# The turn of the row maxima at full width, and three copies per stage moved from ScalarE to VectorE

## The chip, the cores and the metric

The kernel runs on the 8 cores of one Trainium2 chip. Each core works on a sequence of its own (512 tokens of 128 features) with all the weights; the cores don't talk to each other. The metric is device microseconds of the slowest core. Engines by the profile's names: PE is TensorE, PEld its weight load, ACT ScalarE, DVE VectorE, POOL GpSimd, SP the engine that issues most transfers.

## What is computed

A "macaron" block: half a feed-forward, attention, half a feed-forward. The feed-forward here is a small cell network whose cells are attentions of their own, and it is this part that the change touches.

```
def _L0_ffn_ref(inputs, ...):
    nodes = {-1: inputs}
    for c in range(6):
        q = ew[c, 0] * (nodes[in_q] @ We[eq] + be[eq])
        k = ew[c, 1] * (nodes[in_k] @ We[ek] + be[ek])
        v = ew[c, 2] * (nodes[in_v] @ We[ev] + be[ev])
        o = _mha(q, k, v, Wq[c], Wk[c], Wv[c], Wo[c])      # 8 heads of 16, softmax(q k^T / 4) v
        nodes[c] = act_w[c] * o + q
    return _layernorm(nodes[5], ln_g, ln_b)

x = x + 0.5 * _L0_ffn_ref(_layernorm(x), ...)
x = x + _L0_attn_ref(_layernorm(x), ...)                   # 16 heads of 64, rotary, causal
x = x + 0.5 * _L0_ffn_ref(_layernorm(x), ...)
```

The factors of the query and key weights are large (64), so the scores are, and the row maximum has to be taken off exactly before the exponential.

## The kernel before, in words

The program is `macaron`: `ffn` as ffn1, `attention`, `ffn` as ffn2. Every engine's instruction list is written out by hand, with semaphores between the engines; nothing is reordered by a compiler.

In `ffn` a cell's 512 queries go in 4 row blocks of 128 (R = 4), one **stage** each, 24 stages per block of the network (6 cells x 4). A stage has 4 **slots** of two heads, so there are N = 96 slots per ffn. All engines walk through the same positions p = 0, 1, 2, ...; at position p:

- PE computes the scores of slot p, one head at a time (`scores`, L422, 128 queries against 512 keys, rows of 96 since queries and keys are held as products of bf16 parts), into two banks.
- DVE takes the negated row maxima of each (`maxima`, L662). POOL splits each into two bf16 parts (`split`, L795 and L799) in `neg_parts`, 128 queries by 4 columns.
- PE turns these with an identity (`turn`, L430, slot p-2) so that they lie along a row: 4 rows of 128, at partitions 96 to 99 of a bank, and ACT places them as extra rows of the queries (`place_neg`, L583).
- PE computes the shifted scores, keys by queries, with the maxima taken off by these rows (`shifted`, L442, slot p-3, two banks k = 0 and 1), ACT takes the exponential of each (`exp`, L575).
- After four heads PE multiplies with the values (`mix`, L455, 32 matmuls, 32 columns of the array for each head, sums of the exponentials included). The result is copied (`mixed_out`, L590), turned by PE ("tokens", L467), divided by the sums on DVE (L671, L674), turned back once per stage ("heads", L474), copied (L596) and multiplied into the node (L481, L483), which ACT writes (L599).

Within one position the order on each engine is

```
PE:  scores(p,0), jobs, shifted(p-3,0), scores(p,1), turn(p-2), shifted(p-3,1), jobs, mix
ACT: jobs, exp(p-3,0), jobs, place_neg(p-2), exp(p-3,1), mixed_out, jobs
DVE: maxima(p,0), jobs, maxima(p,1), jobs
```

`schedule` puts the jobs at fixed thirds of positions. The waits that matter: `scores` waits for the maxima of two heads before (its bank), `shifted(n,0)` for `place_neg(n)` and for the exp that reads its bank, `shifted(n,1)` for exp(n-1,1), `mix` for the exps of its four heads and the copy of the mix before. The tokens, heads and node products share one bank ("work"): L481 waits until the heads are copied out of it.

In the stage's slots, counted from the first after a mix: the first holds the "tokens" of the second group of heads; the second the "heads" and, at its end, a mix; the third the node product and the other "tokens"; the fourth the query projection of a later stage and, at its end, a mix. Four stages per ffn, at the start of cells 3 to 6, also hold the values projection (L499) in the first slot; four hold the keys projection of the next cell (L493) in the second slot, with ACT's first part of it (L611) and DVE's rest (L686), for cells 3 to 6 (a fifth, for cell 2, falls ahead of the first heads). In ffn1 four stages also fold weights (`Fold`).

Of the kernel before, what the change touches and what calls it, by code (L numbers as in the profile page):

```python
# [14 lines left out]
BF16 = mybir.dt.bfloat16  # L15
# [5 lines left out]
P = 128  # L21
# [110 lines left out]
class Shared:  # L132


    def __init__(self, nc, ctx):
# [13 lines left out]
        self.eps = sb("eps", [P, 2])  # L149
        self.touched = sb("touched", [P, 1])  # L150
# [135 lines left out]
def ffn(nc, name, sh, x_in=None, x_out=None, vectors=None, cells=None, load_ahead=None):  # L286
# [4 lines left out]
    with ExitStack() as ctx:  # L291
# [14 lines left out]
        neg_parts = [sb(f"neg_parts{p}", [P, CS, 2, HU], BF16) for p in range(4)]  # L306
# [20 lines left out]

        neg_rows = neg_bank[SHIFT_AT:SHIFT_AT + SHIFT_ROWS, 0, 0:RB]
# [75 lines left out]
        def _(pe):  # L404
# [20 lines left out]
            def turn(n):  # L425

                pe.wait_ge(neg_split, n + 1)
                wait(pe, neg_placed, n)
                for q in range(CS):
                    mm = pe.matmul(neg_rows[:, q * P:(q + 1) * P],  # L430
                                   neg_parts[n % 4][:, q, :, :].rearrange("p a h -> p (a h)"), sh.ident_h[:, :],
                                   start=True, stop=True)
                mm.then_inc(neg_turned, 1)
# [132 lines left out]
        def _(act):  # L566
# [20 lines left out]
            def mixed_out(g):  # L587
                act.wait_ge(mix_done, g + 1)
                wait(act, mix_turned, g - 1)
                act.activation(mixed[g % 2][:, :], mix_out, ACT.Copy).then_inc(mixed_ready, 1)  # L590

            def job(kind, i):
                if kind == "heads":
                    act.wait_ge(heads_turned, i + 1)
                    wait(act, node_product, i)
                    act.activation(heads_out[:, :], work, ACT.Copy).then_inc(heads_ready, 1)  # L596
                elif kind == "node":
# [40 lines left out]
            for p in range(POSITIONS):  # L638
                for j in jobs[p][0]:
                    job(*j)  # L640
                if 0 <= p - EXP_LAG < N:
                    exp(p - EXP_LAG, 0)
                for j in jobs[p][1]:
                    job(*j)
                if 0 <= p - TURN_LAG < N:
                    place_neg(p - TURN_LAG)
                if 0 <= p - EXP_LAG < N:
                    exp(p - EXP_LAG, 1)
                for g in mixes[p]:
                    mixed_out(g)  # L650
                for j in jobs[p][2]:
                    job(*j)

        @block.vector
        def _(dve):
# [8 lines left out]

            def job(kind, i):
                if kind == "tokens":
# [9 lines left out]
                                      op=ALU.mult).then_inc(divided, 1)  # L676
                elif kind == "q":
# [98 lines left out]
            for p in range(POSITIONS):  # L776
                if p < N:
                    maxima(p, 0)
                for j in jobs[p][0]:
                    job(*j)  # L780
                if p < N:
                    maxima(p, 1)
                for j in jobs[p][1]:
                    job(*j)
                for j in jobs[p][2]:
                    job(*j)

        @block.gpsimd
        def _(pool):
            def split(n):  # L790

                m, parts = neg_max[n % 4], neg_parts[n % 4]
                pool.wait_ge(max_done, 2 * n + 2)
                wait(pool, neg_turned, n - 3)
                pool.tensor_tensor(out=parts[:, :, 0, :], in0=m[:, :].rearrange("p (q h) -> p q h", q=CS),  # L795
                                   in1=sh.zero[:, 0:2].rearrange("p (q h) -> p q h", q=CS), op=ALU.add)\
                    .then_inc(neg_step, 1)
                pool.wait_ge(neg_step, n + 1)
                pool.tensor_tensor(out=parts[:, :, 1, :], in0=m[:, :].rearrange("p (q h) -> p q h", q=CS),  # L799
                                   in1=parts[:, :, 0, :], op=ALU.subtract).then_inc(neg_split, 1)  # L800
# [21 lines left out]
            if fold is not None:  # L822
# [21 lines left out]
                pool.wait_ge(const_zeroed, SHIFT_ROWS + 3 + R)  # L844
                for p in range(2):
# [561 lines left out]
```

## Time and profile before

| | |
|---|---|
| median of 3 runs | 632.57 us (632.23 to 634.98) |
| profiled execution, its own time | 635.18 us |
| its span (slowest core, core 3) | 633.6 us; the others 623.5 to 629.6 |
| granted clock, core 3 / the others | 0.973 / 0.980 to 0.990 |
| PE busy | 576.3 us (91%), 6626 instructions |
| PEld busy | 372.2 us (59%) |
| ACT busy | 454.6 us (72%), 1052 instructions |
| DVE busy | 417.5 us (66%), 898 instructions |
| POOL busy | 191.1 us (30%), 553 instructions |

The span runs from the first to the last instruction of a core; the time of the execution is 1.6 us more. PE's busy share includes the pipelined ends of its matmuls: rows of successive matmuls overlap, so the distance between two starts tells what a matmul costs and the duration does not. The attention between the two feed-forwards (some 135 us) isn't touched.

### The profile page before, as it was taken

What the parts mean: (1) busy time and instruction counts of PE and PEld (TensorE: products, weight loads), DVE (VectorE), ACT (ScalarE), POOL (GpSimd) and SP (SyncE); (2) the same over time, 40 slices, a digit from 0 to 9 for tenths busy, and PEclk for the clock granted to TensorE, in tenths of its full rate; (3) what the DMA queues carried; (4) which work ended last, traced back from release to release, by engine and by line L of the source; (5) the groups of instructions that cost most, each with busy time, mean ns of one, the idle gap of its engine ahead of it and who ended that gap; (6) DMA issues with size and microseconds to landing.
All of it is one profiled execution on the core that took longest, in us unless ns stands there. A gap on an engine that the chain in (4) does not pass through costs nothing. (4 is left out here: it accounts for less than half of the span.)

```text
span 633.6 us, 22342 instructions; the slowest of 8 cores (623.5 to 633.6 us)
## 1 busy us (share of the span) xinstructions
PE 576.3 (91%) x6626; PEld 372.2 (59%) x6626; DVE 417.5 (66%) x898; ACT 454.6 (72%) x1052; POOL 191.1 (30%) x553
## 2 busy tenths in 40 slices
PE   4699989999999999797999888799899999999994
PEld 3467756666666666333556563356656676666663
DVE  4277757777767774548678743277667767677763
ACT  2367768888888888365577453088778888888884
POOL 5232232332423221055445100232322423242210
PEclk9889999999999999998999898799999999999997
DMA  3535450221313110021111000541301413131100
GB/s 92 68 87 105 165 131 19 49 53 29 74 24 73 25 28 2 2 53 48 35 47 46 10 1 13 64 75 28 71 22 26 75 23 74 28 77 28 24 6 19
DMA packets 57041, 30.44 MB, mean 48 GB/s; under 512 B 43744, under 2 KB 54112, under 8 KB 56800
## 3 DMA queue, kind: packets, MB, share of 16 engines
q1 hardware_dynamic: 55200, 28.62, 20.7%
q8 instruction: 61, 1.00, 0.7%
q10 hardware_dynamic: 1728, 0.39, 0.6%
q14 instruction: 52, 0.43, 0.3%
HBM read 6.18 MB, written 0.26 MB: 10 GB/s over the span
## 5 line engine op out<-in xcount | busy, mean ns | idle before, releaser
L662 DVE TENSOR_REDUCE ffn_neg_max<-ffn_score 128x1 f32<-128x512 f32 x384 | 256.1, 687 | 103.8 <-PE ffn_score L422 102.3
L575 ACT ACTIVATE ffn_probs<-ffn_shifted 128x512 f32<-128x512 f32 x384 | 229.1, 597 | 17.6 <-PE ffn_shifted L442 10.9
L422 PE MATMUL ffn_score<-keys,queries 96*128 96x512 bf16 x384 | 149.1, 388 | 7.0 <-DMA queries<-ffn_q_parts 6.2
L442 PE MATMUL ffn_shifted<-queries,keys 128*128 128x128 bf16 x1536 | 149.9, 220 | 5.9 <-ACT queries L583 2.4
L442 PEld LDWEIGHTS ffn_shifted<-queries,keys 128*128 128x128 bf16 x1536 | 97.0, 97 | 46.1 <-issue 22.7
L795 POOL TENSOR_TENSOR ffn_neg_parts<-ffn_neg_max,zero 128x2 bf16<-128x2 f32 x192 | 37.4, 195 | 274.2 <-DVE ffn_neg_max L662 274.2
L455 PE MATMUL ffn_mix<-ffn_probs,values 128*32 128x128 f32 x3072 | 103.8, 275 | 2.6 <-ACT ffn_mixed L590 1.2
L455 PEld LDWEIGHTS ffn_mix<-ffn_probs,values 128*32 128x32 f32 x3072 | 79.0, 109 | 14.5 <-issue 8.2
L583 ACT ACTIVATE queries<-ffn_neg 4x256 bf16<-4x256 f32 x192 | 72.4, 377 | 7.3 <-PE ffn_neg L430 2.6
L422 PEld LDWEIGHTS ffn_score<-keys,queries 96*128 96x128 bf16 x384 | 37.8, 98 | 29.5 <-issue 26.8
L799 POOL TENSOR_TENSOR ffn_neg_parts<-ffn_neg_max,ffn_neg_parts 128x2 bf16<-128x2 f32 x192 | 37.4, 195 | 28.3 <-POOL ffn_neg_parts L795 1.3
L430 PEld LDWEIGHTS ffn_neg<-ident_h,ffn_neg_parts 128*4 128x4 bf16 x192 | 15.4, 80 | 50.8 <-issue 50.4
L430 PE MATMUL ffn_neg<-ident_h,ffn_neg_parts 128*4 128x128 bf16 x192 | 41.9, 218 | 0.0
L1305 DVE TENSOR_REDUCE a_neg_max<-a_score 128x2 f32<-128x256 f32 (+3 forms) x32 | 25.6, 821 | 21.8 <-PE a_score L1082 21.7
L1233 ACT ACTIVATE a_probs<-a_score,a_neg_max 128x128 f32<-128x128 f32 (+3 forms) x64 | 33.2, 536 | 7.4 <-DVE a_neg_max L1305 4.3
L590 ACT ACTIVATE ffn_mixed<-ffn_mix 128x128 f32<-128x128 f32 x96 | 26.5, 276 | 15.5 <-PE ffn_mix L455 13.5
L809 POOL TENSOR_TENSOR ffn_q_parts<-ffn_q_left,zero 128x128 bf16<-128x128 f32 x48 | 20.5, 427 | 51.0 <-DVE ffn_q_left L680 51.0
L674 DVE TENSOR_TENSOR ffn_tok_heads<-ffn_work,ffn_inv_sums 128x64 f32<-128x64 f32 x96 | 21.5, 224 | 16.5 <-DVE ffn_inv_sums L671 15.7
L123 PE MATMUL ffn_mix<-zero 128*128 128x512 bf16 x102 | 28.4, 410 | 3.1 <-DVE ffn_k_parts L771 1.9
L467 PE MATMUL ffn_work<-ident,ffn_mixed 128*128 128x128 f32 x96 | 27.0, 281 | 4.4 <-DVE ffn_tok_heads L674 2.2
L1078 PE MATMUL a_score<-a_k_rot,a_q_rot 64*128 64x128 f32 (+3 forms) x128 | 24.7, 483 | 6.1 <-ACT a_probs L1233 3.6
L599 ACT ACTIVATE ffn_nodes<-ffn_work,folded 128x128 f32<-128x128 f32 x48 | 17.7, 369 | 16.5 <-PE ffn_work L483 16.3
(151 smaller groups left out, 753.8 us busy)
## 6 DMA issues: line engine op xcount, KB each, us to landing
keys<-ffn_k_parts SPq DMA_DIRECT2D x72, 128.0 KB, 3.7
queries<-ffn_q_parts SPq DMA_DIRECT2D x276, 32.0 KB, 2.0
fold_given<-in_cells SPq DMA_DIRECT2D x6, 513.5 KB, 5.8
aw_weights<-in_attention_weights SPq DMA_DIRECT2D x1, 2048.0 KB, 10.1
a_q_swap<-a_q_raw SPq DMA_DIRECT2D x28, 64.0 KB, 2.0
a_k_swap<-a_k_raw SPq DMA_DIRECT2D x28, 64.0 KB, 2.0
aw_tables<-in_rope SPq DMA_DIRECT2D x1, 512.0 KB, 11.7
queries<-ffn_q_parts ACTq DMA_DIRECT2D x12, 32.0 KB, 5.2
```

Of the source, the lines that this page charges most:

```text
L123: pe.matmul(bank, sh.zero[:, 0:P], sh.zero[:, :], start=True, stop=True)
L422: pe.matmul(score_bank[:, item % SCORE_BANKS, :], queries[t % R][0:TERM_ROWS, h, q * P:(q + 1) * P], keys[c % 2][0:TERM_ROWS, h, :], start ...
L430: mm = pe.matmul(neg_rows[:, q * P:(q + 1) * P], neg_parts[n % 4][:, q, :, :].rearrange("p a h -> p (a h)"), sh.ident_h[:, :], start=True, ...
L442: mm = pe.matmul(shifted_bank[:, k, at * RB:(at + 1) * RB], keys[t // R % 2][:, h, j * P:(j + 1) * P], queries[t % R][:, h, :], start=True ...
L455: mm = pe.matmul(mix_out[32 * h:32 * h + 32, :], values[c % 2][:, j, GROUP * (g % GROUPS) + h, :], probs[g % CHAIN][:, h, j, :], start=(j ...
L467: mm = pe.transpose(work_bank[:, 0, q * P:(q + 1) * P], mixed[i % 2][:, q * P:(q + 1) * P], sh.ident[:, :])
L575: act.activation(probs[g % CHAIN][:, h, j:j + count, :].rearrange("p j q -> p (j q)"), shifted_bank[:, k, :], ACT.Exp).then_inc(exp_done, 1)
L583: act.activation(queries[t % R][SHIFT_AT:SHIFT_AT + SHIFT_ROWS, s * HU:(s + 1) * HU, :], neg_rows.unsqueeze(1).broadcast_to([SHIFT_ROWS, H ...
L662: dve.tensor_reduce(neg_max[n % 4][:, k:k + 1], score_bank[:, item % SCORE_BANKS, :], AX.X, ALU.max, negate=True).then_inc(max_done, 1)
L795: pool.tensor_tensor(out=parts[:, :, 0, :], in0=m[:, :].rearrange("p (q h) -> p q h", q=CS), in1=sh.zero[:, 0:2].rearrange("p (q h) -> p q ...
L799: pool.tensor_tensor(out=parts[:, :, 1, :], in0=m[:, :].rearrange("p (q h) -> p q h", q=CS), in1=parts[:, :, 0, :], op=ALU.subtract).then_ ...
L1233: last = act.activation(probs[par][:, a, P_AT[i]:P_AT[i] + (i + 1) * P], score_pair[(n + g) % 2][:, a, col:col + (i + 1) * P], ACT.Exp, bi ...
```

## The change

Three things.

1. The maxima are turned as a full 128x128 matrix. `neg_parts` is now one tile of 4 x 128 columns, shared by both feed-forwards and zeroed once by POOL at the start; `split` writes the same 4 columns, now columns 96 to 99 of it; `turn` is one matmul with 128 columns of weights that writes all 128 partitions of the bank. ACT reads the same 4 rows as before.
2. The copy of the mix (`mixed_out`) is made by DVE, at the end of the position, where it stands ahead of the next position's maxima.
3. The copy of the turned heads is made by DVE, where it stands in the jobs behind maxima(p,1).

```diff
+        self.neg_parts = sb("neg_parts", [P, 4, P], BF16)
...
-        neg_parts = [sb(f"neg_parts{p}", [P, CS, 2, HU], BF16) for p in range(4)]
+        neg_parts = [sh.neg_parts[:, p, :] for p in range(4)]
...
+        neg_turn = neg_bank[:, 0, 0:RB]
         neg_rows = neg_bank[SHIFT_AT:SHIFT_AT + SHIFT_ROWS, 0, 0:RB]
...
-                for q in range(CS):
-                    mm = pe.matmul(neg_rows[:, q * P:(q + 1) * P],
-                                   neg_parts[n % 4][:, q, :, :].rearrange("p a h -> p (a h)"), sh.ident_h[:, :],
-                                   start=True, stop=True)
-                mm.then_inc(neg_turned, 1)
+                pe.matmul(neg_turn, neg_parts[n % 4], sh.ident_h[:, :], start=True, stop=True).then_inc(neg_turned, 1)
...
         # ACT
-            def mixed_out(g):
-                act.wait_ge(mix_done, g + 1)
-                wait(act, mix_turned, g - 1)
-                act.activation(mixed[g % 2][:, :], mix_out, ACT.Copy).then_inc(mixed_ready, 1)
-
             def job(kind, i):
-                if kind == "heads":
-                    act.wait_ge(heads_turned, i + 1)
-                    wait(act, node_product, i)
-                    act.activation(heads_out[:, :], work, ACT.Copy).then_inc(heads_ready, 1)
-                elif kind == "node":
+                if kind == "node":
...
-                for g in mixes[p]:
-                    mixed_out(g)
...
         # DVE
+            def mixed_out(g):
+                dve.wait_ge(mix_done, g + 1)
+                wait(dve, mix_turned, g - 1)
+                dve.tensor_copy(mixed[g % 2][:, :], mix_out).then_inc(mixed_ready, 1)
...
+                elif kind == "heads":
+                    dve.wait_ge(heads_turned, i + 1)
+                    wait(dve, node_product, i)
+                    dve.tensor_copy(heads_out[:, :], work).then_inc(heads_ready, 1)
...
                 for j in jobs[p][2]:
                     job(*j)
+                for g in mixes[p]:
+                    mixed_out(g)
...
         # POOL
-                m, parts = neg_max[n % 4], neg_parts[n % 4]
+                m = neg_max[n % 4][:, :]
+                parts = neg_parts[n % 4][:, SHIFT_AT:SHIFT_AT + SHIFT_ROWS].rearrange("q (a h) -> q a h", h=HU)
...
+                pool.memset(sh.neg_parts[:, :, :], 0.0).then_inc(const_zeroed, 1)
+                pool.wait_ge(const_zeroed, SHIFT_ROWS + 4 + R)
                 for p in range(2):
                     pool.memset(values[p][:, :, :, DH:], 1.0).then_inc(values_marked, 1)
```

How the change moves instructions: on DVE, the stage of ffn1 that holds the keys projection of a later cell, before:

```order
L671 RECIPROCAL ffn_inv_sums<-ffn_work 128x4
L674 TENSOR_TENSOR ffn_tok_heads<-ffn_work,ffn_inv_sums 128x64
L662 TENSOR_REDUCE ffn_neg_max<-ffn_score 128x1
L686 SCALAR_TENSOR_TENSOR ffn_k_left<-ffn_project,folded,ffn_k_parts 128x512
L662 TENSOR_REDUCE ffn_neg_max<-ffn_score 128x1 x3
L671 RECIPROCAL ffn_inv_sums<-ffn_work 128x4
```

and of the change, from the same reciprocal on:

```order
L663 RECIPROCAL ffn_inv_sums<-ffn_work 128x4
L666 TENSOR_TENSOR ffn_tok_heads<-ffn_work,ffn_inv_sums 128x64
L649 TENSOR_REDUCE ffn_neg_max<-ffn_score 128x1
L682 SCALAR_TENSOR_TENSOR ffn_k_left<-ffn_project,folded,ffn_k_parts 128x512
L649 TENSOR_REDUCE ffn_neg_max<-ffn_score 128x1
L672 COPY ffn_heads_out<-ffn_work 128x128
L655 COPY ffn_mixed<-ffn_mix 128x128
L649 TENSOR_REDUCE ffn_neg_max<-ffn_score 128x1 x2
L663 RECIPROCAL ffn_inv_sums<-ffn_work 128x4
```

The copies of the heads and of the mix come behind the second maxima of the slot, and so behind the keys' rest, and ahead of the two maxima of the next slot.

On ACT, an ordinary stage of ffn1 from its first slot to the fourth, before:

```order
L590 ACTIVATE ffn_mixed<-ffn_mix 128x128
L575 ACTIVATE ffn_probs<-ffn_shifted 128x512
L583 ACTIVATE queries<-ffn_neg 4x256
L575 ACTIVATE ffn_probs<-ffn_shifted 128x512 x2
L596 ACTIVATE ffn_heads_out<-ffn_work 128x128
L583 ACTIVATE queries<-ffn_neg 4x256
L575 ACTIVATE ffn_probs<-ffn_shifted 128x512
L590 ACTIVATE ffn_mixed<-ffn_mix 128x128
L599 ACTIVATE ffn_nodes<-ffn_work,folded 128x128
```

and of the change:

```order
L573 ACTIVATE ffn_probs<-ffn_shifted 128x512
L581 ACTIVATE queries<-ffn_neg 4x256
L573 ACTIVATE ffn_probs<-ffn_shifted 128x512 x2
L581 ACTIVATE queries<-ffn_neg 4x256
L573 ACTIVATE ffn_probs<-ffn_shifted 128x512
L588 ACTIVATE ffn_nodes<-ffn_work,folded 128x128
```

ACT's list keeps the exps, the placing of the maxima and the node, and loses the three copies between them. PE's list keeps its order.

## Rows read from the trace of the kernel before

**Rows 1.** Windows: one ordinary stage (us, then busy us of each engine, PEclk, DMA).

```profile
101.18:109.69 8.51, 8.27 (x122) 5.51 (x118) 6.16 (x13) 7.43 (x18) 2.36 (x10) 1.00 0.12 27
```

**Rows 2.** Waits: PE's weight load of the turned maxima.

```profile
PEld ffn_neg L430 <- issue: 50.4, 188, 0.8
```

**Rows 3.** Groups by form: ACT and DVE reading banks (busy us, mean ns, idle before).

```profile
L1245 ACT ACTIVATE a_probs_t<-a_turn 128x512 f32<-128x512 f32 x16 | 9.8, 615 | 2.0 <-PE a_turn L1095 2.0
...
L674 DVE TENSOR_TENSOR ffn_tok_heads<-ffn_work,ffn_inv_sums 128x64 f32<-128x64 f32 x96 | 21.5, 224 | 16.5 <-DVE ffn_inv_sums L671 15.7
...
L1323 DVE COPY a_probs_t<-a_turn 128x512 f32<-128x512 f32 x16 | 10.9, 682 | 5.9 <-PE a_turn L1095 5.9
```

**Rows 4.** Timeline: an ordinary stage, PE, ACT, DVE (start us, us, what).

```profile
101.18 0.39 PE L422 MATMUL ffn_score<-keys,queries 96*128 96x512 bf16 x1
101.40 0.39 PE L442 MATMUL ffn_shifted<-queries,keys 128*128 128x128 bf16 x4
101.63 0.38 PE L422 MATMUL ffn_score<-keys,queries 96*128 96x512 bf16 x1
101.67 1.29 DVE L662 TENSOR_REDUCE ffn_neg_max<-ffn_score 128x1 f32<-128x512 f32 x2 [0.66 <-PE ffn_score L422]
101.89 0.60 ACT L575 ACTIVATE ffn_probs<-ffn_shifted 128x512 f32<-128x512 f32 x1 [0.18 <-PE ffn_shifted L442]
101.94 0.22 PE L430 MATMUL ffn_neg<-ident_h,ffn_neg_parts 128*4 128x128 bf16 x1
102.09 0.40 PE L442 MATMUL ffn_shifted<-queries,keys 128*128 128x128 bf16 x4
...
102.51 0.38 PE L422 MATMUL ffn_score<-keys,queries 96*128 96x512 bf16 x1
102.51 0.38 ACT L583 ACTIVATE queries<-ffn_neg 4x256 bf16<-4x256 f32 x1
...
102.91 1.25 ACT L575 ACTIVATE ffn_probs<-ffn_shifted 128x512 f32<-128x512 f32 x2
...
103.03 0.38 PE L442 MATMUL ffn_shifted<-queries,keys 128*128 128x128 bf16 x4
...
103.40 1.29 DVE L662 TENSOR_REDUCE ffn_neg_max<-ffn_score 128x1 f32<-128x512 f32 x2
...
103.71 0.40 PE L442 MATMUL ffn_shifted<-queries,keys 128*128 128x128 bf16 x4
...
104.31 1.08 PE L455 MATMUL ffn_mix<-ffn_probs,values 128*32 128x128 f32 x32
...
105.33 0.39 PE L422 MATMUL ffn_score<-keys,queries 96*128 96x512 bf16 x1
...
107.66 0.38 PE L442 MATMUL ffn_shifted<-queries,keys 128*128 128x128 bf16 x4
```

**Rows 5.** Timeline: second slot of a stage with a values projection in ffn2.

```profile
479.96 0.39 PE L442 MATMUL ffn_shifted<-queries,keys 128*128 128x128 bf16 x4
...
481.09 1.08 PE L455 MATMUL ffn_mix<-ffn_probs,values 128*32 128x128 f32 x32
```

**Rows 6.** Timeline: second and third slot of a keys stage in ffn2.

```profile
490.04 0.75 DVE L686 SCALAR_TENSOR_TENSOR ffn_k_left<-ffn_project,folded,ffn_k_parts 128x512 f32<-128x512 f32 x1 [0.67 <-ACT ffn_k_parts L611]
...
490.71 1.49 DVE L662 TENSOR_REDUCE ffn_neg_max<-ffn_score 128x1 f32<-128x512 f32 x2
...
491.24 0.39 PE L481 MATMUL ffn_work<-ffn_nodes,folded 128*128 128x128 f32 x2
```

**Rows 7.** Timeline: the keys stage of cell 2 in ffn2, where no mix stands.

```profile
451.97 0.46 PE L481 MATMUL ffn_work<-ffn_nodes,folded 128*128 128x128 f32 x2 [0.39 <-ACT ffn_heads_out L596]
452.01 2.00 DVE L662 TENSOR_REDUCE ffn_neg_max<-ffn_score 128x1 f32<-128x512 f32 x3
```

**Rows 8.** Timeline: POOL at the start of ffn1.

```profile
2.77 0.52 POOL L832 MEMSET zero<- 128x512 bf16 x1
...
18.06 0.47 POOL L809 TENSOR_TENSOR ffn_q_parts<-ffn_q_left,zero 128x128 bf16<-128x128 f32 x1 [6.02 <-DVE ffn_q_left L680]
```

More of the change, by code:

```diff
@@ L790, in split @@
             def split(n):
-                m, parts = neg_max[n % 4], neg_parts[n % 4]
+                m = neg_max[n % 4][:, :]
+                parts = neg_parts[n % 4][:, SHIFT_AT:SHIFT_AT + SHIFT_ROWS].rearrange("q (a h) -> q a h", h=HU)
                 pool.wait_ge(max_done, 2 * n + 2)
                 wait(pool, neg_turned, n - 3)
-                pool.tensor_tensor(out=parts[:, :, 0, :], in0=m[:, :].rearrange("p (q h) -> p q h", q=CS),
-                                   in1=sh.zero[:, 0:2].rearrange("p (q h) -> p q h", q=CS), op=ALU.add)\
+                pool.tensor_tensor(out=parts[:, 0, :], in0=m, in1=sh.zero[:, 0:2], op=ALU.add)\
                     .then_inc(neg_step, 1)
                 pool.wait_ge(neg_step, n + 1)
-                pool.tensor_tensor(out=parts[:, :, 1, :], in0=m[:, :].rearrange("p (q h) -> p q h", q=CS),
-                                   in1=parts[:, :, 0, :], op=ALU.subtract).then_inc(neg_split, 1)
+                pool.tensor_tensor(out=parts[:, 1, :], in0=m, in1=parts[:, 0, :], op=ALU.subtract).then_inc(neg_split, 1)
             def job(kind, i):
```

## The prediction, made before the changed kernel was run

> **What bounds the kernel now.** I read the window of one ordinary stage first, then the timeline of the same stage, then the stages with a projection in them. In the window [rows 1] TensorE (PE) is busy 8.27 of 8.51 us, ScalarE (ACT) 7.43 and VectorE (DVE) 6.16, at a granted clock of 1.00. PE looks like the bound. The timeline says something finer [rows 4]. The matmul of the turned maxima (L430) starts 0.31 us after the scores ahead of it (101.63 to 101.94), though the scores before it let the next matmul go after 0.22 (101.18 to 101.40); and the shifted scores start 0.15 after it (102.09), though four 128-column matmuls make way for the next in 0.23 (101.40 to 101.63), one in 0.06. So a turn costs 0.46 with the scores ahead of it where 0.28 would do: 0.18 to 0.19 us are lost around it, and its weight load sat idle before it 188 times of 192, 50.4 us in all, with no releaser [rows 2].
>
> But PE also waits. At 103.03 the shifted scores of the second slot start 0.30 after they could (102.51 + 0.22), and exactly 0.14 after ACT's copy of the maxima ends (102.51 + 0.38). That is a loop: shifted scores 101.40, exp 101.89 (0.49 later), place 102.51 (0.62), shifted scores 103.03 (0.52): **1.63 us**, with no turn of the maxima in it, since the turn at 101.94 is done long before ACT comes to the place at 102.51. The second half of the stage closes the same loop at 107.66. So a stage is two loops on ACT, joined by a stretch on PE: shifted scores, scores, turn, shifted scores, mix.
>
> **The change, part by part.**
> *The turn at full width.* 192 turns lose their two gaps, 0.19 each. What of it counts in an ordinary stage? The first and third slot's turns lie inside the ACT loops: nothing. Those of the second and fourth stand between 103.03 and 103.71 (0.68). Without gaps PE would be there 0.50 after 103.03, but these shifted scores need their bank, read by ACT's second exp (the first of the two at 102.91, 0.60 long like that of 101.89): 102.91 + 0.60 + 0.14 = 103.65. So 0.06 counts, not 0.19, and as much in the second half of the stage: **0.12 us per ordinary stage**. Bounds: 0.06 if the mix is held by something else (it starts 0.15 after ACT's exp of 102.91 x2 ends, 104.16 to 104.31 [rows 4]; I know no semaphore for that, so I don't count it), and 0.76 if all four turns counted (4 x 0.19).
>
> In a stage with a values projection PE does 0.9 us more and doesn't wait for ACT: from its shifted scores at 479.96 to its mix at 481.09 there is no gap but the turn's [rows 5]. There the first two turns count in full and the last loop gives 0.06: 2 x 0.19 + 0.06 = **0.44**. There are 4 of these per block (cells 3 to 6).
>
> The Trainium skill (TensorEngine Tiling (Array Packing), Key Properties) says that a change of the tiling mode drains TensorE, not just a change of tile. The trace agrees with it: the gaps stand on both sides of a 128*4 matmul. By that rule alone the sum would be all 192 x 0.19 = 36 us; by the rows of ACT's loop it is a tenth of that.
>
> *The copies.* ACT loses 96 copies of the mix and 48 of the heads; DVE gets them. No row has DVE copying 128x128 out of a bank. Both engines copy the same turned tile of 128x512, ACT in 615 ns, DVE in 682 [rows 3]; the row nearest in size is L674, 64 columns out of a bank in 224 ns. Between the two a column costs (682 - 224) / 448 = 1.02 ns, so 128 columns take 224 + 65 = **0.29 us**; I calculate with 0.28, since L674 has a second operand. Bounds: 0.22 (L674) and 0.42 (half as much again). The Trainium skill (VectorE: DVE Perf Modes, Specifications) places ScalarE closer to PSUM and VectorE closer to SBUF, which speaks against this move; the row of 682 against 615 agrees. By it each copy costs some 0.07 more than on ACT, 10 us over the 144 copies if all lay on the path, against the nothing of my sum.
>
> For the mix I cost it at nothing. The copy now stands in DVE's queue ahead of the next slot's maxima. The mix of the second slot starts at 104.31 and takes 1.08; its result can be copied at about 105.49 to 105.77, and the next maxima can't start before their scores, 105.33 + 0.49 (101.18 to 101.67) = 105.82 [rows 4]. It fits by 0.05. If the copy took 0.42 the maxima would be 0.09 late, which is still covered: the scores that wait for them (102.51) stand 0.30 ahead of the place on which PE waits.
>
> For the heads the copy stands behind the slot's second maxima. In an ordinary stage these end at 104.69 (103.40 + 1.29), the copy at 104.97, and the node product, first behind the scores of 105.33 (105.55), needs it 0.14 before: covered by 0.44 [rows 4], and by some 0.35 once PE comes sooner. **Where a keys projection stands in the slot it isn't covered.** DVE there waits for ACT's part of the keys (L686, 490.04), then takes the maxima at 490.71, and only then the copy. Two maxima take 1.29 and each 0.69, so they overlap by 0.09: 490.71 + 0.69 - 0.09 + 0.28 + 0.14 = 491.73 for L481, which started at 491.24 [rows 6]. It comes 0.49 late; 0.06 of it comes back in the last loop: **0.43 lost**, at the three keys stages of cells 4 to 6. In cell 3's keys stage (projected in cell 2, where no mix stands in that slot) L481 was waiting for the heads already, 0.39 us: 452.01 + 0.69 - 0.09 + 0.28 + 0.14 = 453.03 against 451.97, 1.06 late [rows 7]. PE's slack and two turns behind it give back about 0.40: **0.66 lost**.
>
> ACT loses two copies of the mix and one of the heads per stage, none of which stands between the starts of the loop (101.40, 101.89, 102.51, 103.03), so I cost its relief at nothing.
>
> *The rest.* The memset of the zeroed tile, 128x512, goes into GpSimd's queue once, ahead of a wait for DVE; the same size takes 0.52 there (L832), and GpSimd then idles 6.02 us for DVE [rows 8], which hides it; without that cover it would cost its 0.52. GpSimd's two operations per slot keep their size.
>
> **Sum.** Per block of 24 stages: 16 x 0.12 = 1.92 and 4 x 0.44 = 1.76 gained, 3 x 0.43 = 1.29 and 0.66 lost: 1.73 gained. Two blocks: 3.5 us. The profiled execution took 635.18, so it would be 631.7; it stands 2.6 above the median. Against the median 632.57 that is **629.1 us**.
>
> **Rivals.**
> 1. *The ends of the loops hold more than I think.* The mix stays 0.15 behind ACT's exp, and an ordinary stage gives 0.06 instead of 0.12: 32 x 0.06 = 1.9 less, 1.6 gained, **631.0**. For it: the 0.15 of [rows 4]; against it: at 481.09 the mix keeps no such distance [rows 5].
> 2. *PE's time counts nearly everywhere*, since ACT, freed of 144 copies, runs ahead and the loops loosen. If every stage gave what a values stage gives, 48 x 0.44 = 21, **611.4**; if all gaps counted, 36, 596.6. For it: PE's 8.27 of 8.51 [rows 1]. Against it: the loop of 1.63 has none of the copies moved in it.
> 3. *Slower: the copy of the heads queues on DVE.* The place is L481, which waits for it. If the delay of the keys stages is the 1.06 of [rows 7] in all 8 of them and nothing comes back, 8.5 are lost, 3.5 are gained in the values stages and, with the node's path in place of the turn's, nothing in the others: 5.0 slower, **637.6**. It decides from the point where DVE falls more than 0.35 behind in ordinary stages: from there each further 0.1 costs 40 x 0.1 = 4 us. For it: DVE gets 0.85 us more work per stage on 6.16 of 8.51. Against it: DVE idles through each mix.
> 4. The change does what it says or not: if the gaps around L430 don't come from its width, the turns give nothing and the copies cost 5.1 (6 x 0.49 + 2 x 1.06), 637.6. This goes with rival 3.
>
> **How the numbers follow.** The forecast has 0.62, rival 1 0.13, rival 2 0.11, rivals 3 and 4 0.14. A measurement of this kernel can tell 0.5% (3.2 us) from no change: 629.4 and 635.7. The forecast's own terms (a turn 0.06 to 0.19, a keys stage 0.43 to 1.06, an ordinary stage 0.06 to 0.3) spread it over 623 to 632; 629.1 is next to the lower bound, and I put 0.36 of its 0.62 under 629.4, since the unwalked stages with folding in them hold PE longest. Faster: 0.36 + 0.11 = 0.47. Same: 0.26 + 0.13 = 0.39. Slower: 0.14. The range leaves out the far end of rival 2 and of rivals 3 and 4: 618 to 636.
>
> **What would show it.** Right: the weight load of the turn with hardly any idle time before it, and the shifted scores some 0.06 after it where no bank is waited for; an ordinary stage of about 8.4 us instead of 8.51 [rows 1]; still 1.63 from one slot's shifted scores to the next where ACT places between them; DVE copies of 0.28; L481 waiting for DVE's heads in the keys stages, and in no others. Wrong: ordinary stages under 8.1 us (rival 2), L481 waiting in ordinary stages or DVE copies over 0.4 (rival 3), or the gap of 0.31 ahead of L430 unchanged (rival 4).

## The result, and the profile after

The changed kernel takes 636.33 us (median of 20 runs, 633.09 to 639.79) against 633.12 for the kernel before (20 runs on the same chip): ratio **1.0041, 95% interval 1.0024 to 1.0057**, that is 1.5 to 3.6 us slower. I had predicted 629.1 and faster. The ratio, here and in every run below, leaves out executions in which part of the chip ran slower at a lower clock (one of the 20 before, 669.07), and so isn't the quotient of the two medians. The profiled execution took 637.31 us with a span of 635.8 (core 5).

Stages of the slowest core, from the first scores of a stage to those of the next: first ffn, an ordinary stage, a values stage, a keys stage. Columns: window, its length, busy us (and instructions) of PE, PEld, DVE, ACT, POOL, granted clock, DMA share, GB/s.

```profile
104.60:113.05 8.45, 8.07 (x121) 5.70 (x118) 6.83 (x16) 6.69 (x15) 2.37 (x10) 1.00 0.11 23
113.05:121.51 8.46, 8.46 (x130) 6.56 (x126) 6.64 (x16) 7.12 (x16) 2.37 (x10) 1.00 0.13 28
121.51:130.98 9.47, 8.94 (x123) 6.14 (x119) 7.71 (x18) 7.27 (x16) 4.59 (x12) 1.00 0.37 79
```

And the same three stages of the kernel before, on its slowest core, the first of which is [rows 1]; the last row is cell 3's keys stage in the second ffn:

```profile
109.69:118.56 8.87, 8.87 (x129) 6.37 (x126) 6.21 (x13) 7.91 (x19) 2.37 (x10) 1.00 0.12 26
118.56:127.53 8.97, 8.97 (x124) 5.85 (x120) 6.92 (x14) 7.90 (x19) 4.59 (x12) 1.00 0.39 87
...
447.76:459.58 11.82, 10.10 (x130) 6.62 (x126) 6.52 (x12) 8.60 (x20) 5.78 (x16) 1.00 0.48 93
```

which after is

```profile
448.98:461.60 12.62, 9.51 (x130) 6.73 (x127) 7.25 (x15) 8.14 (x17) 5.78 (x16) 1.00 0.43 88
```

So: ordinary 0.06 less, values 0.41 less, keys 0.50 more, cell 3's keys 0.80 more.

The ordinary stage itself, by the timeline (PE, ACT, DVE), answers to [rows 4]:

```profile
104.82 0.39 PE L440 MATMUL ffn_shifted<-queries,keys 128*128 128x128 bf16 x4
...
105.05 0.38 PE L424 MATMUL ffn_score<-keys,queries 96*128 96x512 bf16 x1
...
105.27 0.22 PE L431 MATMUL ffn_neg<-ident_h,neg_parts 128*128 128x128 bf16 x1
105.31 0.60 ACT L573 ACTIVATE ffn_probs<-ffn_shifted 128x512 f32<-128x512 f32 x1 [0.44 <-PE ffn_shifted L440]
105.33 0.38 PE L440 MATMUL ffn_shifted<-queries,keys 128*128 128x128 bf16 x4
...
105.93 0.38 ACT L581 ACTIVATE queries<-ffn_neg 4x256 bf16<-4x256 f32 x1
...
106.45 0.38 PE L440 MATMUL ffn_shifted<-queries,keys 128*128 128x128 bf16 x4
...
107.07 0.38 PE L440 MATMUL ffn_shifted<-queries,keys 128*128 128x128 bf16 x4
...
107.73 1.08 PE L453 MATMUL ffn_mix<-ffn_probs,values 128*32 128x128 f32 x32
```

The gaps around the turn are gone: 105.05 to 105.27 to 105.33, where 0.31 and 0.15 stood. ACT's loop is what it was: 104.82, 105.31, 105.93, 106.45, again 1.63. And the shifted scores of 107.07 start 0.62 after those of 106.45 instead of 0.68, as predicted. But the mix starts 1.28 after 106.45, just as it started 1.28 after 103.03 before. What was won in front of it was not passed on.

From the page's groups, DVE's copy of the mix (busy us, mean ns | idle before): 290 ns, where I calculated with 280.

```profile
L655 DVE COPY ffn_mixed<-ffn_mix 128x128 f32<-128x128 f32 x96 | 27.9, 290 | 41.7 <-PE ffn_mix L453 41.5
```

Of the waits after, four rows (engine, waited for: us in all, times, longest): the turn's weight load, 50.4 us in [rows 2], is down to nothing, and L479 (L481 before) now waits ten times for DVE's heads: in the eight keys stages and in the two tails.

```profile
PEld ffn_mix L453 <- issue: 9.6, 38, 0.9
...
PE ffn_work L479 <- DVE ffn_heads_out L672: 6.9, 10, 1.6
...
PE ffn_work L465 <- DVE ffn_mixed L655: 2.8, 2, 1.5
...
PEld ffn_neg L431 <- issue: 0.2, 1, 0.2
```

"2 times, 2.8" on the third row is the **tail** of each ffn, which my sum had left out. Core 2 before, end of the first ffn:

```profile
249.03 1.08 PE L455 MATMUL ffn_mix<-ffn_probs,values 128*32 128x128 f32 x32
...
250.28 0.28 ACT L590 ACTIVATE ffn_mixed<-ffn_mix 128x128 f32<-128x128 f32 x1 [2.29 <-PE ffn_mix L455]
...
252.88 0.46 PE L481 MATMUL ffn_work<-ffn_nodes,folded 128*128 128x128 f32 x2 [0.36 <-ACT ffn_heads_out L596]
```

and after, the same core:

```profile
249.05 1.08 PE L453 MATMUL ffn_mix<-ffn_probs,values 128*32 128x128 f32 x32
...
250.90 0.35 DVE L708 SCALAR_TENSOR_TENSOR ffn_gained<-ffn_project,ffn_moments,vectors 128x128 f32<-128x128 f32 x1
251.17 0.28 DVE L655 COPY ffn_mixed<-ffn_mix 128x128 f32<-128x128 f32 x1
...
251.59 0.30 PE L465 MATMUL ffn_work<-ident,ffn_mixed 128*128 128x128 f32 x1 [1.47 <-DVE ffn_mixed L655]
...
253.82 0.77 PE L479 MATMUL ffn_work<-ffn_nodes,folded 128*128 128x128 f32 x2 [0.40 <-DVE ffn_heads_out L672]
```

The last mix is done at the same time, but DVE's queue holds the statistics of the final layer norm (L700, L704, L708, three of each) ahead of the copy: it starts 0.89 later, and the node product is 0.92 later (4.77 after the mix, not 3.85). The node's matmul then takes 0.77 instead of 0.46: the clock has fallen. The stretch at 253 on core 2 and the one ahead of it, before (columns as above; the granted clock stands behind POOL's):

```profile
249.00:253.00 4.00, 2.61 (x38) 1.50 (x40) 2.63 (x11) 2.43 (x6) 0.00 (x0) 1.00 0.01 2
253.00:257.00 4.00, 3.82 (x20) 1.91 (x21) 2.54 (x12) 0.37 (x1) 0.00 (x0) 1.00 0.03 6
```

and after:

```profile
249.00:253.00 4.00, 2.08 (x37) 1.32 (x38) 2.43 (x10) 2.04 (x4) 0.00 (x0) 1.00 0.02 4
253.00:257.00 4.00, 3.60 (x13) 1.82 (x14) 2.49 (x11) 0.37 (x1) 0.00 (x0) 0.57 0.00 0
```

A clock of 0.57 over the window means most of it at the lower of the two levels (1.2 instead of 2.4 GHz); PE was busy 2.08 of the 4 us ahead of it, where it had been busy 2.61 before. All eight cores after have such a stretch between 253 and 274 us; none has one there before. On six of them it starts 2.7 to 4.3 us behind the start of the last mix; cores 1 and 5 have it only 16 to 17 us behind it, inside the attention, and core 3 has both.

### The profile page after: what moved, and what is told of

Its sections match the earlier page's. It is cut to its first block and busy times, and to the rows that moved or that the text cites. A ratio compares the mean times of both kernels' runs of the same rounds, so it can differ in the third digit from the quotient of the medians.

```text
span 635.8 us, 22344 instructions; the slowest of 8 cores (625.0 to 635.8 us)
## 1 busy us (share of the span) xinstructions
PE 564.0 (89%) x6626; PEld 381.1 (60%) x6626; DVE 452.6 (71%) x1042; ACT 420.1 (66%) x908; POOL 191.0 (30%) x554
## 5 line engine op out<-in xcount | busy, mean ns | idle before, releaser
L440 PE MATMUL ffn_shifted<-queries,keys 128*128 128x128 bf16 x1536 | 148.2, 219 | 8.4 <-issue 2.5
L440 PEld LDWEIGHTS ffn_shifted<-queries,keys 128*128 128x128 bf16 x1536 | 102.9, 97 | 59.3 <-issue 34.4
L794 POOL TENSOR_TENSOR neg_parts<-ffn_neg_max,zero 128x2 bf16<-128x2 f32 x192 | 37.4, 195 | 276.1 <-DVE ffn_neg_max L649 275.8
L655 DVE COPY ffn_mixed<-ffn_mix 128x128 f32<-128x128 f32 x96 | 27.9, 290 | 41.7 <-PE ffn_mix L453 41.5
L797 POOL TENSOR_TENSOR neg_parts<-ffn_neg_max,neg_parts 128x2 bf16<-128x2 f32 x192 | 37.4, 195 | 27.6 <-POOL neg_parts L794 0.4
L431 PE MATMUL ffn_neg<-ident_h,neg_parts 128*128 128x128 bf16 x192 | 42.2, 220 | 0.0
L1304 DVE TENSOR_REDUCE a_neg_max<-a_score 128x2 f32<-128x256 f32 (+3 forms) x32 | 25.5, 821 | 19.2 <-PE a_score L1081 19.2
L1316 DVE TENSOR_SCALAR a_probs<-a_probs,a_inv_sums 128x128 f32<-128x128 f32 (+1 forms) x64 | 29.3, 528 | 0.9
```

What stands on the lines that cost most here:

```text
L431: pe.matmul(neg_turn, neg_parts[n % 4], sh.ident_h[:, :], start=True, stop=True).then_inc(neg_turned, 1)
L440: mm = pe.matmul(shifted_bank[:, k, at * RB:(at + 1) * RB], keys[t // R % 2][:, h, j * P:(j + 1) * P], queries[t % R][:, h, :], start=True ...
L794: pool.tensor_tensor(out=parts[:, 0, :], in0=m, in1=sh.zero[:, 0:2], op=ALU.add)\
L797: pool.tensor_tensor(out=parts[:, 1, :], in0=m, in1=parts[:, 0, :], op=ALU.subtract).then_inc(neg_split, 1)
L1316: last = dve.tensor_scalar(probs[par][:, a, cols], probs[par][:, a, cols], inv_sums[par][:, a, i:i + 1], None, ALU.mult)
```

## The experiments

Theory A: the width gains some 7 us, the copies lose more; the heads' copy in the keys stages, the mix's in the tails. Rivals: the width itself costs (B); DVE's copies eat the width's gain in ordinary stages (C). Then, for the mix's start: PE's own waits (S) against ACT's exp (E). Each kernel was timed beside the kernel before on its chip.

**1. The kernel before against itself.** 

> The kernel before, run against itself. Every theory: 0.0, and the interval says what difference between two runs of one program can still be told; the granted clocks of its cores, the same beside those of the others (mean about 0.98), say how much of a difference of half a percent could be the clock's. If its ratio is off 1 by more than 0.2%, the +0.41% of the change can't be split into parts of one microsecond by whole times, and only stages inside the traces can.

Measured: 634.05, ratio 0.9998 (0.9981 to 1.0015). The 0.41% can be told from no change; its parts of under 1 us can only be read from traces.

**2. The width alone** (both copies on ACT, as before; the rest of the change's diff). 

> The turn at full width alone; both copies stay on ScalarE. Theory A (the width gains, the copies lose more): ordinary stage 8.41 as in the changed kernel (0.05 less than 8.46), values stage 8.43 (0.44 less), keys stages some 0.2 less than before instead of 0.5 more, no later ffn tails, no half-clock stretch at 253 to 274 us: 2 x (16 x 0.05 + 4 x 0.44 + 4 x 0.2) = 6.7 less, so about 626.4 against 633.1, ratio 0.989. Theory B (the width itself costs what the copies seem to: a full-width matmul in place of a quarter of the array changes the clock's grants): the added half-clock stretch is here too and the ratio is 0.995 or over. Theory C (the ordinary stage kept its 8.41 because DVE's copies took back part of the width's gain): ordinary stage 8.34, as predicted, ratio 0.986.

Measured: 627.10, **ratio 0.9886 (0.9862 to 0.9910)**. Its stages (slowest core), as above:

```profile
97.81:106.27 8.46, 8.09 (x122) 5.72 (x118) 6.16 (x13) 7.42 (x18) 2.37 (x10) 1.00 0.13 27
106.27:114.72 8.45, 8.45 (x130) 6.55 (x126) 6.21 (x13) 7.78 (x19) 2.37 (x10) 1.00 0.12 25
114.72:123.37 8.65, 8.55 (x123) 6.03 (x120) 6.83 (x14) 7.83 (x19) 4.59 (x12) 1.00 0.38 85
```

Theory A, nearly to the number; no core has the stretch at 253 to 274. B and C are out: with ACT copying, the ordinary stage gives no more than with DVE copying. The sign of the result comes from the copies.

**3. The copies alone** (the turn as before). 

> Both copies on VectorE alone; the turn stays on a quarter of the array. Theory A: ordinary stage 8.46 as before, values stage 8.87, keys stages of cells 4 to 6 some 0.7 more than 8.92, cell 3's 1.0 to 1.3 more, each ffn tail 0.5 to 1.1 later, a half-clock stretch at 253 to 274 us: 6 x 0.7 + 2 x 1.2 + 1.6 + 1.7 = 9.9 more, about 643, ratio 1.015. Theory B: no added half-clock stretch, ratio at most 1.008. Theory C: ordinary stages already longer than 8.46 by about 0.07.

Measured: 639.71, ratio 1.0088 (1.0061 to 1.0115). Ordinary 8.50, values 8.88, keys 9.53, cell 3's in the second ffn 12.81. Less than I expected in all (only four cores have the stretch), but of the right kind: ordinary and values stages don't move, keys stages do. The copies alone cost 5.6 us; on top of the width they cost 9.8 (1.0041 against 0.9886).

**4. The tails' copies back on ACT** (first edit: ACT's loop; second: DVE's).

```
+                if p >= N:
+                    for g in mixes[p]:
+                        mixed_out(g)
...
-                elif kind == "heads":
+                elif kind == "heads" and i < STAGES - 1:
```

> The changed kernel, with the copies of the mix and of the heads that stand after the last scores' slot of each ffn given back to ScalarE (the three or so copies of each tail), all others on VectorE. Theory A (tails and clock): the last mix's copy no longer queues behind the statistics jobs on VectorE, the middle part (last score of the first ffn to first score of the second) falls from 156.3 back to 155.2, the second tail from 19.6 to 19.1, and the half-clock stretch at 253 to 274 us goes with the idle PE that preceded it: 1.1 + 0.5, and up to 1.7 for the clock if its middle part does not hold that already; about 634.0 to 634.7 against 636.3, ratio 1.000 to 1.003. Rival: the middle part is late from the clock alone, whatever VectorE does: the ratio stays at 1.004.

Measured: 633.26, ratio 0.9990 (0.9967 to 1.0014). From the last mix to the node product 3.86 again (core 1: 252.90 to 256.76), and no core has the stretch at 253 to 274. From the last scores to the end of the span it is 18.2 to 18.9 us, against 19.6 to 20.0 with the change. So the tails hold 0.5%, some 3.2 us: a third of what the copies cost (9.8 us). The two ratios' intervals leave 1.4 to 5.0 for it. The profiled execution of this run was the slowest of its twelve (637.70), but its tails can be read by themselves, as means over the cores: from the last scores of the first ffn to the first of the second 155.8 us, against 157.2 with the change and 156.3 before; from the last scores to the end 18.6, against 19.8 and 19.2. By these rows the tails cost 2.6 against run 4 and 1.5 against the kernel before. On single cores of these three programs the first of these parts lies anywhere from 154 to 160, with the half-clock stretches of the attention in it.

**5. Width, and the mix's copy alone on DVE.** 

> Full width, the copy of the mix on VectorE, the copy of the heads on ScalarE. Theory A (in the blocks only the copy of the heads costs; in the tails the copy of the mix): ordinary stage 8.41 and keys stages 8.66 as with the width alone, so sums of the stages equal to those of the width alone (ffn2 199.2); the last mix's copy queues behind the statistics jobs in both tails, 0.7 to 1.1 each, and the half-clock stretch at 253 to 274 us comes: about 628.5 to 630.5, ratio 0.992 to 0.995. Rival (both copies share the block's loss, since VectorE's queue is longer by each): keys stages 8.9 to 9.1 and the ratio 0.998 or over.

Measured: 630.42, ratio 0.9949 (0.9931 to 0.9967). Keys stage 8.66, and all eight cores have the stretch, at 250 to 255. From the last mix to the node product of the first ffn it is 5.0 to 5.3 us.

**6. Width, and the heads' copy alone on DVE.** 

> Full width, the copy of the heads on VectorE, the copy of the mix on ScalarE. Theory A: keys stages 9.45 and cell 3's 12.6 to 13.3, as in the changed kernel, ordinary stages 8.41, ffn2's stages sum to 202.6 again; the tail loses only what the heads' copy waits for there (under 0.3 each) and no half-clock stretch at 253 to 274: 7 above the width alone less the tails, about 633.5 to 635, ratio 0.999 to 1.002. Rival: keys stages 9.0 to 9.2, ratio 0.995 or less, as the mix's copy no longer delays VectorE's maxima there.

Measured: 632.61, ratio 0.9985 (0.9972 to 0.9998). Keys stage 9.43, no core has the stretch. 5 and 6 part the loss: against the width alone, by the ratios, the mix's copy costs 0.6% (4.0 us), in the tails; the heads' 1.0% (6.3 us), in the keys stages.

**7. The width alone, and PE leaves out waits that an earlier wait of its own covers.**

```
+class Once:
+    def wait_ge(self, sem, value):
+        if value > self.waited.get(id(sem), 0):
+            self.waited[id(sem)] = value
+            self.engine.wait_ge(sem, value)
...
-            read = {}
+            pe, read = Once(pe), {}
```

> The width alone, and PE leaves out every wait whose semaphore and value an earlier wait of PE in the same block already covered (648 waits, about 13 per stage; in an ordinary stage the turn loses one, the heads one, each mix all three). Theory S (after a stall PE's sequencer works off the waits ahead of the mix one by one, some 0.11 each, and this holds the mix, so the lost gaps around the turn gave 0.05 instead of 0.12): the mix follows the heads' matmul by 0.2, ordinary stage 8.41 less 0.2 to 0.3 is 8.1 to 8.2, about 40 stages x 0.25 = 10 below the width alone: 615 to 619, ratio 0.970 to 0.977. Theory E (the mix is held by ScalarE's exp, which ends 0.15 before it): dropping waits that are already met changes nothing, 8.41 and ratio 0.989.

Measured: 621.46, ratio 0.9814 (0.9783 to 0.9846). Ordinary stage 8.20, values 8.41, keys 8.64. The same slot with the width alone:

```profile
133.63 0.38 PE L440 MATMUL ffn_shifted<-queries,keys 128*128 128x128 bf16 x4
...
134.48 0.30 PE L472 MATMUL ffn_work<-ident,ffn_tok_heads 128*128 128x128 f32 x1
134.84 1.08 PE L453 MATMUL ffn_mix<-ffn_probs,values 128*32 128x128 f32 x32
```

and with the waits left out:

```profile
133.82 1.25 ACT L587 ACTIVATE ffn_probs<-ffn_shifted 128x512 f32<-128x512 f32 x2
...
133.94 0.38 PE L454 MATMUL ffn_shifted<-queries,keys 128*128 128x128 bf16 x4
...
134.78 0.28 PE L486 MATMUL ffn_work<-ident,ffn_tok_heads 128*128 128x128 f32 x1
135.00 1.08 PE L467 MATMUL ffn_mix<-ffn_probs,values 128*32 128x128 f32 x32
```

The mix follows the heads after 0.22 instead of 0.36, and the shifted scores that PE waited on after 1.06 instead of 1.21. Each wait left out had been met already: PE had waited for the same or a higher count earlier in its list. And the mix at 135.00 starts before ACT's exps end (133.82 + 1.25 = 135.07): it isn't these that hold it, so E is out.

**8. The width alone, and two more waits ahead of each turn, met already.**

```
-                wait(pe, neg_placed, n)
+                for _ in range(3):
+                    wait(pe, neg_placed, n)
```

> The width alone, and PE waits for the copy of the maxima three times instead of once ahead of each turn: two more waits per slot that are met already when they are reached. Theory S: two times 0.11 more from the released shifted scores to the mix in the second and fourth slots, nothing in the first and third (there they are worked off while PE is ahead): ordinary stage 8.41 + 0.44 = 8.85, 627 + 16 = 643, ratio 1.010 to 1.02. Theory E: 8.41 and ratio 0.989, as waits already met cost nothing.

Measured: 636.98, ratio 1.0050 (1.0024 to 1.0076), 10 us over the width alone. The same slot:

```profile
139.46 0.38 PE L441 MATMUL ffn_shifted<-queries,keys 128*128 128x128 bf16 x4
139.68 0.38 PE L424 MATMUL ffn_score<-keys,queries 96*128 96x512 bf16 x1
140.03 0.22 PE L432 MATMUL ffn_neg<-ident_h,neg_parts 128*128 128x128 bf16 x1
...
140.77 1.08 PE L454 MATMUL ffn_mix<-ffn_probs,values 128*32 128x128 f32 x32
```

The turn now starts 0.35 behind its scores, not 0.22, the mix 1.31 behind the stalled shifted scores, not 1.21. The ordinary stages are 8.6 to 8.7: 0.2 more, half of the 0.44 expected. S holds in kind, with half the size. The trace also keeps a record of each wait, which the timeline leaves out: in the slot of run 2 the three ahead of the mix stand at 134.52, 134.63 and 134.74 and its weight load at 134.81; in the slot of run 8 the three ahead of the turn stand at 139.72, 139.82 and 139.93, its weight load at 140.00. So one takes 0.11 us, though all were met. The Trainium skill (Perfetto Trace Analysis, Sequencer-only Instruction) says that a sequencer fetches the next instruction only when the one before has waited and executed, so that it takes them one by one; these records, and the 1.06 and 1.31 us of runs 7 and 8 against 1.21, agree.

**9. DVE's job on the keys behind the heads' copy** (the second piece stands behind the slot's second maxima and the jobs of the second third).

```
                 for j in jobs[p][0]:
-                    job(*j)
+                    if j[0] != "k":
+                        job(*j)
...
+                for j in jobs[p][0]:
+                    if j[0] == "k":
+                        job(*j)
```

> The changed kernel, but VectorE takes its job on the projected keys behind the second maxima and the copy of the heads of that slot, no longer ahead of them. Theory K (the copy of the heads is late in keys stages because VectorE waits there for ScalarE's part of the keys, then takes the maxima, and only then copies): keys stages of cells 4 to 6 fall from 9.45 to between 8.66 and 8.8, cell 3's by 0.5 or more, 6 x 0.7 + 2 x 0.6 = 5.4 less than 636.3: about 631, ratio 0.995 to 0.998. Rival H (the copy of the heads is late there because it stands behind the maxima at all, or because PE reaches the node's matmul earlier there than elsewhere): 9.3 or over, ratio 1.003 to 1.005. In neither does an ordinary stage leave 8.41, and the stretch at 253 to 274 us stays.

Measured: 630.39, ratio 0.9928 (0.9902 to 0.9953). Keys stage 8.66 (9.47 with the change), cell 3's in the second ffn 11.50 (12.62), ordinary 8.38. Theory K, and more than the 5.4 us expected: 6 x 0.81 + 2 x 1.12 = 7.1 less than the change, by the ratios 7.2. What is left over the width alone, 0.4% or 2.7 us, is of the size of the tails' share in run 4. A keys stage of the changed kernel, DVE and the node product:

```profile
125.09 0.75 DVE L682 SCALAR_TENSOR_TENSOR ffn_k_left<-ffn_project,folded,ffn_k_parts 128x512 f32<-128x512 f32 x1 [0.67 <-ACT ffn_k_parts L600]
...
125.76 0.68 DVE L649 TENSOR_REDUCE ffn_neg_max<-ffn_score 128x1 f32<-128x512 f32 x1
...
125.86 0.39 PE L424 MATMUL ffn_score<-keys,queries 96*128 96x512 bf16 x1
...
126.36 0.28 DVE L672 COPY ffn_heads_out<-ffn_work 128x128 f32<-128x128 f32 x1
...
126.79 0.46 PE L479 MATMUL ffn_work<-ffn_nodes,folded 128*128 128x128 f32 x2 [0.53 <-DVE ffn_heads_out L672]
```

and with the job moved:

```profile
124.17 0.28 DVE L672 COPY ffn_heads_out<-ffn_work 128x128 f32<-128x128 f32 x1
...
124.37 0.74 DVE L682 SCALAR_TENSOR_TENSOR ffn_k_left<-ffn_project,folded,ffn_k_parts 128x512 f32<-128x512 f32 x1
...
124.80 0.39 PE L424 MATMUL ffn_score<-keys,queries 96*128 96x512 bf16 x1
...
125.03 0.39 PE L479 MATMUL ffn_work<-ffn_nodes,folded 128*128 128x128 f32 x2
```

The node product stands 0.23 behind its scores instead of 0.93.

**10. All three mends on the changed kernel** (4, 7 and 9). 

> The changed kernel with three mends at once: the keys' job behind the heads' copy, the copies of the two tails on ScalarE, PE's repeated waits left out. If what is left of VectorE's copies costs nothing and ScalarE's relief gives nothing, its time is that of the full width with PE's repeated waits left out, 621.5, ratio 0.981, with 8.20 in ordinary stages and 8.64 in keys stages. If ScalarE's relief counts where ScalarE is the bound (the fifth stage of the first ffn took 0.8 less in the changed kernel), it is 0.8 to 1.5 better: ratio 0.979. If VectorE, now with less slack since PE comes 0.2 sooner to each mix, is late with its copies in ordinary stages, these take 8.3 or more and the ratio is 0.985 or over.

Measured: **617.74, ratio 0.9736 (0.9703 to 0.9769)**, the best of all and below run 7, though by stages (8.19, 8.41, 8.63) it is the same. No cost of the copies on DVE can be seen any more. Where the 3.7 us against run 7 come from isn't settled: in the profiled executions the mean span differs by 1.9, and most of it lies in the first stage of the second ffn (medians over the cores: 7.50 against 9.83), over which run 7 has a half-clock stretch in all cores, run 10 in three.

**11. Six matmuls of zeros in the tail's gap.**

```
+                    if x_out is None and i == GROUPS * STAGES - 1:
+                        fill(pe, sh, shifted_bank[:, 0, :], FILL_LAST_MIX)
```

> The changed kernel with six matmuls of zeros more (128x512, 0.22 each) on PE in the first ffn's tail, in the 1.47 us in which PE waits for the last copy of the mix. Theory I (PE's idle time there brings the half-clock stretch at 253 to 274 us): the stretch is gone in most cores, the matmuls of the node take 0.49 and 0.39 again instead of 0.77 and 0.64, and the middle part falls from 156.3 by 0.5 to 1.2: ratio 1.002 to 1.004. Rival J (the stretch comes from what PE did earlier, or the fills are no work that counts): it stays, and so does 156.3; the ratio is 1.004 or over.

Measured: 637.48, ratio 1.0060 (1.0034 to 1.0085). The stretch close behind the last mix, which six cores have with the change, is gone in all (the node's matmul takes 0.46 on core 2, not 0.77). The later one, 16 to 17 us behind the mix, stands on three cores (at 267 or 268), as on three with the change. The time from the mix to the node stays 4.77. Theory I is right about what brings the near stretch, but the ratio isn't lower than the change's 1.0041: nothing that could be measured was won.

**12. Each mix copied twice by DVE** (the added copy also waits for the one added before it, which is done by then).

```
+                dve.tensor_copy(mixed_again[:, :], mix_out).then_inc(once_more, 1)
                 dve.tensor_copy(mixed[g % 2][:, :], mix_out).then_inc(mixed_ready, 1)
```

> The changed kernel, with VectorE copying each mix once more, into a tile that nobody reads, ahead of the copy that counts: 96 copies of 0.29 more, each on the path from the mix to its transposes. Theory L (the copy of the mix is covered by VectorE's slack in every stage, as the prediction had it: 0.05 plus the 0.30 of the scores that wait for the maxima; it costs in the tails alone): ordinary stages stay within 0.05 of 8.41, keys stages gain at most 0.1, each tail 0.29: 636.3 + 0.6 to 1.5, ratio 1.004 to 1.007. Theory M (the cover is used up by the single copy, so VectorE is next to being the bound): from 0.1 to 0.5 more in each ordinary stage, 4 to 20 us, ratio 1.010 to 1.035.

Measured: 641.90, ratio 1.0153 (1.0132 to 1.0173). Between L and M. An ordinary stage takes 8.51 (its first slot grows by 0.23, the next shrinks by nearly as much), so the cover is there. In the values stages, where PE doesn't wait for ACT, it isn't: 8.87 against 8.46 in the first of them on the slowest cores, and by medians over the cores 8.64 to 9.00 against 8.43 to 8.56 in all eight; keys stages 9.66 against 9.47. A copy of 0.29 fitted there and one of 0.58 did not.

## Why the prediction was wrong, step by step

- **The turn's gaps** (0.19 each, gone with the width): right, they went in every slot. With the width alone the kernel is 1.1% faster, 7.2 of the 36 us that all 192 gaps come to. The Trainium skill's rule that a change of tiling mode drains TensorE (TensorEngine Tiling (Array Packing), Key Properties) agrees with the gap of 0.09 on each side of the narrow matmul (0.31 against 0.22, 0.15 against 0.06).
- **Values stage 0.44**: right, 0.41. **ACT's loop of 1.63**: right, unchanged.
- **Ordinary stage 0.12**: mis-sized, it gave 0.06, the lower bound that I had named. "I know no semaphore for that, so I don't count it" was the error. The mix was held by PE's own waits, worked off one by one after the stall (runs 7 and 8); the 0.15 behind ACT's exp went away in run 7, where the mix starts 0.07 ahead of it. Cost: 16 x 0.06, 1 us per ffn. Rival 1 had this size, with ACT's exp as what holds the mix, which it isn't; alone it would have left the change faster.
- **Keys stages 0.43**: measured 0.50, and 0.82 against the width alone (9.47 and 8.65). The path was right to 0.01: maxima to node product 1.03, I had 1.02, and run 9 shows that the job on the keys is its head. But I took the start of the node product from the trace before; with the gaps gone PE comes there 0.3 earlier, waits for the same DVE chain, and this gain of the width (8.97 to 8.65 in run 2) is lost too. **Cell 3's 0.66**: 0.80 in the second ffn; 12.62 with the change, 11.70 with the width alone.
- **The mix's copy costs nothing**: right in the blocks (run 5: keys 8.66, ordinary 8.46, and the first 23 stages of the second ffn sum to 199.3 against 199.2 with the width alone, medians over the cores; run 12 shows how little was left). **Wrong in the tails**, the step that was missing: the sum was made over 24 stages, and DVE's queue behind the last scores, full of statistics jobs, was not read. 0.92 at the first tail by the rows, and 3.2 us in all by run 4's ratio, 2.6 by its rows, with the stretch at half clock in it. How much of these is the clock's stays open: run 4 removes delay and stretch together, and run 11 removed the near stretch and won nothing.
- **ACT's relief costs nothing and gives nothing**: no run contradicts it for certain. The fifth stage of the first ffn fell from 10.91 to 10.02 (medians over the cores), and with the copies alone to 10.16, with the width alone only to 10.75, as if ACT's relief counted there. But three cores took 9.9 in it before already, two take 10.8 with the change, and run 4 has a median of 10.54 with nearly all copies on DVE: not shown.
- **The heads' copy in ordinary stages**: right, nothing. **The memset**: right, nothing to be seen.

The sum with the measured sizes closes, as far as intervals of 1.5 us allow. The width: 32 x 0.06 in ordinary stages, 8 x 0.41 in values stages, 6 x 0.32 and 2 x 0.12 in keys stages, 7.4 us gained; run 2 measured 1.14%, 7.2. The copies: 6 x 0.82 and 2 x 0.92 in keys stages, 6.8 lost, and 3.2 in the tails (run 4's ratio, not rows): 10.0, where the runs gave 9.8. Together 2.6 slower, and 2.6 was measured; the forecast was 3.5 faster. Of the 6.1 us between the two, the tails, which the sum left out, are 3.2, the ordinary stages 1.9 (32 x 0.06), the keys stages 0.7 (6 x 0.07 and 2 x 0.14) and the values stages 0.2 (8 x 0.03). The close fit is partly luck: the tails' term alone is uncertain by 1.8 us. Rival 3 had the place of the larger part (the heads' copy on DVE) and the sign; it was half the size of its 5.0, and without the tails the change would have come out about level.

## What to carry to other kernels

An operation that changes engines joins a queue: walk that queue at every place where the operation stands, the tail after the last loop too, and give each place a term. When a change makes a waiting engine come sooner, price the waits behind it from the new arrival, not from the trace's. And where an engine starts late behind a stall and no producer explains it, count the waits that stand in its own list: leaving out 648 that others covered gave 0.7% (0.9886 to 0.9814).

## What I had not expected of the hardware

- A wait of PE that has been met long ago isn't free behind a stall. Two more per turn cost 0.2 us in a stage (8.41 to 8.6), that is 0.05 each at the two places where they count, of the 0.11 that each takes; the weight load of the turn then waited 91 times for "issue", 27.4 us in all:

```profile
PEld ffn_neg L432 <- issue: 27.4, 91, 0.4
```

With the covered waits left out (run 7), the mix's weight load waited 4 times for "issue", not 39 as in run 2:

```profile
PEld ffn_mix L467 <- issue: 2.3, 4, 0.8
```

- DVE copied the mix out of its bank in 290 ns where ACT took 276 (means of 96 each). The Trainium skill (VectorE: DVE Perf Modes, Specifications) places ScalarE closer to PSUM; the traces agree, but by 14 ns a copy, where my sentence on that rule had 70; the queue was the price.
- One longer wait of PE in the first tail, 1.4 to 1.7 us instead of 0.6, was followed by a stretch at half the clock, which starts within 5.3 us of the start of the last mix, on many cores but not on all: six of eight with the change, four in runs 3 and 9, seven in run 12, all eight in run 5. Where the mix's last copy wasn't late, no core had one there before or in runs 2, 4, 6, 7 and 8 (in run 10 one did, at 250).
